# An attention and mixture-of-experts layer: the main loop rewritten by pairs of heads, with row-grouped score matmuls and plain float32 expert blocks

## The chip, the cores and the metric

One Trainium2 chip, one of its cores. The metric is the time on the device of one execution, in microseconds (us). Engines: PE is TensorE (PEld its weight loads), DVE is VectorE, ACT is ScalarE, POOL is GpSimd, SP is SyncE, which issues most DMAs.

## The reference

The input x is 8 x 512 tokens of 128 numbers. It is normalised, then goes two ways, and the layer returns `x + s * g`:

```
xn = layernorm(x)
# s: attention, 16 query heads of 8 on 8 key/value heads of 8, full softmax over 512 keys
scores = einsum('bsnd,btnd->bnst', q4, k4) / sqrt(8);  a_dot = softmax(scores) @ v4
a_mem  = (elu(q) @ memory) / (elu(q) @ memory_norm)
s = a_dot * (1 - w) + a_mem * w            # w = sigmoid(memory_weight)
# g: 8 experts of 128 -> 512 -> 128, the best 2 of each token by xn @ router_w.T
h = gelu(xn @ w1[e].T + b1[e]);  y[e] = h @ w2[e].T + b2[e]
g = silu(sum over the 2 experts of softmax(top logits) * y[e])
return x + s * g
```

All in float32.

## The kernel before, in words

**Front (all engines, up to some 86 us).** x is loaded by batch (8 batches of 4 tiles of 128 tokens), normalised, turned, and multiplied with the value and router weights. DVE picks the two experts of each token and gives each (token, expert) a slot in `x_slots` in DRAM, so that the slots of an expert are together in halves of 256; POOL scatters the rows of xn with their gate there (line 455, 64 indirect DMAs). q and k are split into a high part (fp32r) and a low part, written to DRAM (`q_rows`, `k_rows`) and read back stacked: a head takes 26 rows of a quadrant of 32 (high, low, high parts and two rows for the maxima).

**The loop (`unit_loop`).** There are 32 units: a unit is 4 query heads (j = 0 to 3) of one batch. For a unit and each of 4 chunks c of 128 queries or keys and each head j there is

- a score matmul for the maximum: 128 queries by 512 keys (line 925, `scores`), and a DVE reduction to the negated maximum (line 739, `maxima`);
- a score matmul the other way, 128 keys by 512 queries (line 913, `probabilities`), in which the two extra rows subtract the maximum, and the exp on ACT (line 563, `exps`);
- for each chunk, the sums of probabilities times values: four matmuls of 32 columns each on 128 x 32 groups of the array (line 937, `sums`), over all four chunks into one bank of PSUM.

The keys stand in `k_zero` with one head's 32 rows in each of four copies and zeros in the other rows, so every score matmul uses all 128 rows. Score banks: two for the maxima (0, 1) and two for the exps (4, 5), four in stages without expert blocks, one matmul to a bank. Between maxima and probabilities of a unit the 16 maxima of a token are turned on PE (line 988), split by DVE into m_hi and m_lo (lines 751, 753) and put by two DMAs of SP into rows 24 and 25 of the quadrants of `q_stack` (line 386). Step t works on the maxima of unit t, the probabilities of unit t-1, the output of unit t-2 (transposes at line 1008, DVE lines 769 to 777), and from step 4 on one of 20 expert blocks of 512 slots (two halves, each with its own expert).

**An expert block** runs in three passes for precision: POOL splits the weights into high and low parts (lines 469, 472), ACT and DVE the rows, DVE and POOL the hidden values (lines 801, 804, 476). The hidden part takes 24 matmuls of 256 columns (lines 953 to 955), Gelu on ACT in 8 instructions (line 598) between two loads of the ACT table (lines 593, 601), the result 24 more (lines 971 to 973), a bias, 4 transposes, the gate, and a store to `y_slots`. The matmuls of the block are put by hand between score matmuls so that PE does not wait for the ACT and DVE steps.

**End.** When all blocks are stored POOL gathers each token's two rows (line 487, 64 indirect DMAs, the second 32 adding), ACT takes Silu of them in step 31, ahead of the exps of the last unit, and DVE multiplies and adds x in the last step (lines 827, 829).

The order on each engine is the program order; all waits are on semaphores. SP's queue is one: queries two units ahead, keys by pairs of units, weights and rows of the next block, the rows of maxima, and the stores.

Of the kernel before, what the change touches and what calls it, by code (L numbers as in the profile page):

```python
# [33 lines left out]
U32 = mybir.dt.uint32  # L34
# [19 lines left out]
XW = DM + 1  # L54
# [14 lines left out]

C_IDENT, C_BELOW, C_ONES = 0, P, 2 * P  # L70
# [3 lines left out]
C_ALL = C_KONE + 1  # L74
# [14 lines left out]
def unit_loop(eng, step):  # L89

    first, last = 8, 20
    for t in range(first):
        step(t, t, lambda k: (t + k) // 4, lambda k: (t + k) // 2)
    with eng.Fori(0, (last - first) // 4) as i:
        for s in range(first, first + 4):
            step(s, i * 4 + s, lambda k: i + (s + k) // 4, lambda k: i * 2 + (s + k) // 2)
    for t in range(last, STEPS):
        step(t, t, lambda k: (t + k) // 4, lambda k: (t + k) // 2)  # L100
# [6 lines left out]
def has_block(n):  # L107
    return 0 <= n < BLOCKS


def no_block(st):

    return not (has_block(st - FIRST_BLOCK) or has_block(st - FIRST_BLOCK - 1))


def score_bank(u, n):

    return (4, 5, 2, 3)[n % 4] if no_block(u + 1) else 4 + n % 2


def max_bank(u, n):

    return n % 4 if u == 0 else n % 2


def build(nc, x, wq, wk, wv_router, mem_block, mem_weight, w_experts, b_experts, consts_in, out):
    ctx = ExitStack()
    with ctx:
# [3 lines left out]
        def sem(name):  # L132
# [4 lines left out]
        y_slots = nc.dram_tensor("y_slots", [BLOCKS * BS, DM], F32, kind="Internal").ap()  # L137
# [15 lines left out]
        k_one = consts[:, C_KONE:C_KONE + 1]  # L153
        xs = sb("xs", [P, TILES, DM])
# [14 lines left out]
        warm = sb("warm", [P, 2])  # L169
        stats = sb("stats", [P, TILES, 6])  # L170
# [8 lines left out]
        k_zero = sb("k_zero", [P, 2, 4, SEQ], F32R)  # L179
# [21 lines left out]
        h_lo = sb("h_lo", [P, FT, BS], F32R)
# [48 lines left out]
        k_in = [sem("k_in0"), sem("k_in1")]  # L250
# [6 lines left out]
        block_in = [sem("block_in0"), sem("block_in1")]  # L257
        w_hi_ready, w_split = sem("w_hi_ready"), sem("w_split")
        xt_psum, x_hi_ready, x_lo_ready = sem("xt_psum"), sem("x_hi_ready"), sem("x_lo_ready")
        h_psum, h_ready, h_hi_ready, h_lo_ready, h_lo_pool = (  # L260
            sem(k) for k in ("h_psum", "h_ready", "h_hi_ready", "h_lo_ready", "h_lo_pool"))
        y_psum, y_copied, yt_psum, yt_ready, y_stored = (
            sem(k) for k in ("y_psum", "y_copied", "yt_psum", "yt_ready", "y_stored"))
        gathered = [sem("gathered0"), sem("gathered1")]
        x_again, silu_ready, fin_ready, stored = (sem(k) for k in ("x_again", "silu_ready", "fin_ready", "stored"))
# [14 lines left out]
        def _(sp):  # L280
            sp.dma_start(consts[:], consts_in).then_inc(in_w, 16)
            for b in range(BATCH):
                sp.dma_start(xs[:, b * TPB:(b + 1) * TPB, :], x_view[:, b]).then_inc(in_x[b], 16)
                if b == 1:
                    for dst, src in ((wvr[:], wv_router), (mw[:], mem_weight.partition_broadcast(P)), (wqp[:], wq),
                                     (memb[:], mem_block), (wkp[:], wk)):
                        sp.dma_start(dst, src).then_inc(in_w, 16)
            sp.wait_ge(setup, 1)
            for n in range(BLOCKS):
                sp.dma_start(x_slot_blocks[n],  # L290
                             q_stack[:].bitcast(F32).rearrange("p j s -> p (j s)")[:, 0:4 * XW]
                             .rearrange("p (h w) -> p h w", h=2))\
                  .then_inc(zeros_stored, 16)
# [17 lines left out]
            def load_queries(st, u):  # L311

                for j in range(4):
                    for row, n in ((0, DH), (DH, HL + 2)):
                        sp.dma_start(q_stack[32 * j + row:32 * j + row + n, st % 4, :].bitcast(F32),
                                     q_rows[bass.ds(u * 4 + j, 1), 0:n].rearrange("a r s -> (a r) s"))\
                          .then_inc(q_in[st % 4], 16)

            def load_keys(sp_pair, pair):

                for j in range(4):
                    for row, n in ((0, HL), (HL, DH)):
                        sp.dma_start(k_zero[32 * j + row:32 * j + row + n, sp_pair % 2, j, :].bitcast(F32),
                                     k_rows[bass.ds(pair * 4 + j, 1), 0:n].rearrange("a r s -> (a r) s"))\
                          .then_inc(k_in[sp_pair % 2], 16)

            def expert(k):
                return sp.value_load(expert_of[0:1, k:k + 1] if isinstance(k, int) else expert_of[0:1, bass.ds(k, 1)],
                                     min_val=0, max_val=EXPERTS - 1)

            def load_block(st, n, experts):
                for h, e in enumerate(experts):
                    sp.dma_start(w_raw[:, h], w_experts[bass.ds(e, 1)].rearrange("a p w -> p (a w)"))\
                      .then_inc(block_in[(st - FIRST_BLOCK) % 2], 16)
                    sp.dma_start(bias[:, (st - FIRST_BLOCK) % 2, h, :],
                                 b_experts[bass.ds(e, 1)].rearrange("a p w -> p (a w)")).then_inc(block_in[(st - FIRST_BLOCK) % 2], 16)
                if st == FIRST_BLOCK:
                    for k in range(2):
                        sp.wait_ge(scattered[k], 16 * TILES)
                sp.dma_start(x_rows[:, (st - FIRST_BLOCK) % 2].rearrange("p (h q) d -> p h (q d)", h=2),  # L340
                             x_slot_blocks[n] if isinstance(n, int) else
                             x_slot_blocks[bass.ds(n, 1)].rearrange("a p h w -> p (a h) w")).then_inc(block_in[(st - FIRST_BLOCK) % 2], 16)

            def step(st, t, batch, half):

                if has_unit(st + 2):
                    if st >= 2:
# [833 lines left out]
```

## Time and profile before

| | |
|---|---|
| runs | 700.56 us median of 3 (698.99 to 702.5) |
| the profiled execution | span 699.5 us; the page has no other time of its own |
| PE, PEld, DVE, ACT, POOL busy | 621.1, 376.5, 552.3, 476.9, 385.4 us |
| instructions | 12,292 |
| DMA | 70.02 MB, 100 GB/s in the mean |
| granted TensorE clock | 0.958 in the mean |

The span runs from the first to the last instruction of one execution. Busy time of PE is modelled at the ends of matmuls, so the distance from start to start says more than a duration. A group of the page gives a line, its operation with output and inputs, how often it ran, its busy time, the mean of one, and the idle time of its engine ahead of it with what ended that.

### The profile page before, as it was taken

How to read it: one execution, taken by the hardware profiler on the slowest of the kernel's cores; microseconds unless marked ns; L12 is line 12 of the kernel's file. 1: busy time of each engine (PE TensorE's matmuls, PEld its weight loads, DVE VectorE, ACT ScalarE, POOL GpSimd, SP SyncE). 2: the span in 40 equal slices, each digit the busy share in tenths (PEclk: the TensorE clock that was granted, in tenths of full speed). 3: DMA queues.
4: the chain of work that ended last, by engine and by line, in shares of the span. 5: the costliest groups of instructions: out<-in, count | busy, mean ns of one | idle time of the engine just before them, and what ended most of it. 6: DMA issues, size and time to landing. Idle time of an engine off the chain costs nothing.

```text
span 699.5 us, 12292 instructions
## 1 busy us (share of the span) xinstructions
PE 621.1 (89%) x3524; PEld 376.5 (54%) x3524; DVE 552.3 (79%) x1114; ACT 476.9 (68%) x930; POOL 385.4 (55%) x284
## 2 busy tenths in 40 slices
PE   0846589997999999999999999999999999999945
PEld 0723344445666666666666666666666644444412
DVE  5686688765888888888888888888888878888816
ACT  4625316664878788877878887787888756666664
POOL 4427757535355664445566444556654427778840
PEclk9969859998999999999999999999999999999987
DMA  8927642223373133433323333332333012234213
GB/s 245 238 59 217 172 139 69 63 90 100 113 211 92 56 95 101 116 104 97 90 57 94 99 115 104 97 95 63 93 92 116 29 38 77 77 51 60 36 23 120
DMA packets 59371, 70.02 MB, mean 100 GB/s; under 512 B 14528, under 2 KB 43456, under 8 KB 59328
## 3 DMA queue, kind: packets, MB, share of 16 engines
q1 hardware_dynamic: 51648, 61.07, 30.5%
q0 software_dynamic: 7680, 8.43, 5.7%
q8 instruction: 20, 0.33, 0.2%
q14 instruction: 23, 0.19, 0.1%
HBM read 45.28 MB, written 23.67 MB: 99 GB/s over the span
## 4 chain that ended last, share of the span: by engine, by line
PE 57%; DVE 14%; POOL 12%; issue 6%; DMA 5%; SPq 3%; ACT 1%; DVEq 0%; POOLq 0%; ACTq 0%
PE ps L925 13%; PE ps L913 11%; POOL xs L487 11%; PE ps L937 10%; DVE neg_max L739 5%; PE ps L953 3%; PE ps L971 3%; PE ps L972 3%; PE ps L973 3%; PE ps L954 3%; PE ps L955 3%; DMA k_rows<-k_split 2%; DVE att L777 1%; PE ps L1077 1%; PE ps L1072 1%
## 5 line engine op out<-in xcount | busy, mean ns | idle before, releaser
L739 DVE TENSOR_REDUCE neg_max<-ps 128x1 f32<-128x512 f32 x512 | 333.5, 684 | 74.2 <-PE ps L925 73.6
L563 ACT ACTIVATE probs<-ps 128x512 f32<-128x512 f32 x512 | 277.6, 604 | 151.6 <-PE ps L913 150.7
L925 PE MATMUL ps<-k_zero,q_stack 128*128 128x512 f32 x512 | 218.0, 439 | 11.8 <-DVE neg_max L739 9.5
L913 PE MATMUL ps<-q_stack,k_zero 128*128 128x512 f32 x512 | 209.6, 429 | 15.5 <-ACT probs L563 10.3
L476 POOL TENSOR_TENSOR h_lo<-scratch,h_hi 128x512 fp32r<-128x512 f32 x40 | 51.7, 1292 | 175.5 <-DVE h_hi L801 175.5
L913 PEld LDWEIGHTS ps<-q_stack,k_zero 128*128 128x128 f32 x512 | 97.9, 192 | 91.3 <-ACT probs L563 73.1
L925 PEld LDWEIGHTS ps<-k_zero,q_stack 128*128 128x128 f32 x512 | 98.9, 195 | 76.5 <-DVE neg_max L739 60.6
L937 PE MATMUL ps<-probs,v_pair 128*32 128x512 f32 x1024 | 136.9, 607 | 0.7 <-ACT probs L563 0.7
L472 POOL TENSOR_TENSOR w_lo<-scratch,w_hi 128x1024 fp32r<-128x1024 f32 x40 | 95.5, 2387 | 3.1
L487 POOL DMA_INDIRECT xs<-y_slots,slots x64 | 80.1, 1252 | 20.5 <-issue 18.8
L469 POOL TENSOR_TENSOR w_hi<-scratch,consts 128x1024 fp32r<-128x1024 f32 x40 | 76.7, 1918 | 21.5 <-DMA scratch<-x_slots 18.6
L598 ACT ACTIVATE scratch<-ps,bias 128x256 f32<-128x256 f32 x160 | 64.5, 470 | 15.8 <-PE ps L955 13.7
L455 POOL DMA_INDIRECT x_slots<-xn,slots x64 | 62.9, 983 | 19.8 <-issue 18.9
L801 DVE CAST h_hi<-scratch 128x512 fp32r<-128x512 f32 x80 | 47.5, 594 | 0.0
L953 PE MATMUL ps<-x_hi,w_hi 128*128 128x256 f32 x160 | 47.0, 294 | 0.0
L971 PE MATMUL ps<-h_hi,w_hi 128*128 128x256 f32 x160 | 46.7, 292 | 0.0
L972 PE MATMUL ps<-h_lo,w_hi 128*128 128x256 f32 x160 | 45.7, 286 | 0.0
L973 PE MATMUL ps<-h_hi,w_lo 128*128 128x256 f32 x160 | 45.6, 285 | 0.0
L954 PE MATMUL ps<-x_lo,w_hi 128*128 128x256 f32 x160 | 45.0, 281 | 0.0
L955 PE MATMUL ps<-x_hi,w_lo 128*128 128x256 f32 x160 | 44.9, 281 | 0.0
L937 PEld LDWEIGHTS ps<-probs,v_pair 128*32 128x32 f32 x1024 | 20.2, 108 | 42.6 <-issue 31.5
L953 PEld LDWEIGHTS ps<-x_hi,w_hi 128*128 128x128 f32 x160 | 30.1, 188 | 17.7 <-ACT scratch L598 16.8
(113 smaller groups left out, 692.6 us busy)
## 6 DMA issues: line engine op xcount, KB each, us to landing
scratch<-in_w_experts SPq DMA_DIRECT2D x40, 512.0 KB, 3.6
x_slots<-q_stack SPq DMA_DIRECT2D x20, 258.0 KB, 7.4
scratch<-x_slots SPq DMA_DIRECT2D x20, 258.0 KB, 4.5
y_slots<-scratch SPq DMA_DIRECT2D x20, 256.0 KB, 2.2
q_stack<-q_rows SPq DMA_DIRECT2D x128, 36.0 KB
q_rows<-q_split SPq DMA_DIRECT2D x16, 256.0 KB
xs<-in_x SPq DMA_DIRECT2D x8, 256.0 KB, 5.0
k_rows<-k_split SPq DMA_DIRECT2D x16, 128.0 KB
```

The costliest lines, as they stand in the source:

```text
L469: pool.tensor_tensor(w_hi[:, :, w], w_raw[:, :, w], ones[:, 0:1].unsqueeze(2).to_broadcast([P, 2, FF]), ALU.mult).then_inc(w_hi_ready, 1)
L472: pool.tensor_tensor(w_lo[:, :, w], w_raw[:, :, w], w_hi[:, :, w].bitcast(F32), ALU.subtract)\
L487: pool.indirect_dma_start(out=xs[:, t, :], out_offset=None, in_=y_slots, in_offset=bass.IndirectOffsetOnAxis(ap=slots[:, k, t:t + 1], axis=0),
L563: A.activation(probs[:, n % 8, :], ps[:, score_bank(st, n), :], ACT.Exp, scale=SCALE).then_inc(p_ready, 1)
L739: V.tensor_reduce(neg_max[:, st % 2, 4 * j + c:4 * j + c + 1], ps[:, max_bank(st, n), :], AX.X, ALU.max, negate=True).then_inc(max_ready, 1)
L913: T.matmul(ps[:, score_bank(st, n), :], k_zero[:, (st // 2) % 2, j, P * c:P * (c + 1)], q_stack[:, st % 4, :], start=True, stop=True).then ...
L925: T.matmul(ps[:, max_bank(st, n), :], q_stack[:, st % 4, P * c:P * (c + 1)], k_zero[:, (st // 2) % 2, j, :], start=True, stop=True).then_i ...
L937: ins = T.matmul(ps[32 * j:32 * j + 32, 6, :], v_pair[:, (st // 2) % 2, c, VW * j:VW * j + 32], probs[:, 4 * (c % 2) + j, :], start=(c == ...
L953: T.matmul(ps[:, 2 + f % 2, r], w_hi[:, h, w], x_hi[:, r], start=True, stop=False)
L971: T.matmul(ps[:, 2, r], w_hi[:, h, w], h_hi[:, f, r], start=(f == 0 and h == 0), stop=False)
L972: T.matmul(ps[:, 2, r], w_hi[:, h, w], h_lo[:, f, r], start=False, stop=False)
L973: ins = T.matmul(ps[:, 2, r], w_lo[:, h, w], h_hi[:, f, r], start=False, stop=(f == FT - 1 and h == 1))
```

## The change

The loop over steps becomes a straight list of slots k from -11 to 257, the same list on each engine. Slot k works on pair k: one chunk c and two heads (j0, j0+1) of unit k // 8, and ahead of it on the maxima of pair k + 11. Expert blocks start at slot 21 and then every 10 slots: rows turned at offset 0, the four hidden parts at 2, 4, 6 and 8, Gelu at 11, result at 21. The sums are in even slots; the maxima of a unit are turned in slot 8u - 3, its output in slot 8u + 9.

- Score matmuls take 32 rows (`q_stack[r]`, `k_rot[r]`), a head's own; `k_zero` with its zeros goes. Two for the maxima go to banks 0 and 1 (in the eleven slots of the front in turn 0, 1 and 2, 3) and two for the exps to banks 2 and 3.
- One DVE reduction reads two banks, one exp reads two banks.
- Expert matmuls are plain float32: hidden part f is two matmuls of 256 columns, the result 16 of 128 columns with the hidden values as the stationary operand, so that it comes out by token and needs no transposes. The bias of the hidden part is added by DVE, Gelu is one ACT instruction over 4 x 512, the exp table comes back with one small instruction. Weights come in two buffers of two parts.
- Rows carry a token number beside their gate; POOL multiplies the result by the gate and scatters it to `y_tokens`, from which plain DMAs load it by batch at slots 230 and 238. Silu is computed as y/2 (1 + tanh(y/2)), with gates halved, from slot 240 on. The residual x is read from `xs`, which stays.
- POOL adds the output of a unit to `att`; in the front POOL sets `pads` first and waits for the weights before its other memsets; ACT fills `k_rot` in one instruction.

```diff
+PAIRS = UNITS * 8
+LEAD = 11
+LAST = PAIRS + 2
+MOE_FIRST, MOE_STEP = 21, 10
+RELOAD, FINAL = 230, 240
...
+def max_bank(i):
+    return 2 * (i % 2) if i < LEAD else 0
...
 # on PE
+            def scores(k):
+                i = k + LEAD
+                if has_pair(i):
...
+                    if i >= LEAD:
+                        pe.wait_ge(max_ready, i)
+                    elif i >= 2:
+                        pe.wait_ge(max_ready, i - 1)
+                if has_pair(k):
+                    if k % 8 == 0:
+                        pe.wait_ge(m_rows, 32 * (k // 8 + 1))
+                    if k >= 1:
+                        pe.wait_ge(p_ready, k)
+                if has_pair(i):
+                    u, c, j0 = pair_at(i)
+                    for j in (j0, j0 + 1):
+                        r = slice(32 * j, 32 * j + 32)
+                        T.matmul(ps[:, max_bank(i) + j - j0, :], q_stack[r, u % 4, P * c:P * (c + 1)],
+                                 k_rot[r, u // 2 % 3, :], start=True, stop=True).then_inc(s_psum, 1)
+                if has_pair(k):
+                    u, c, j0 = pair_at(k)
+                    for j in (j0, j0 + 1):
+                        r = slice(32 * j, 32 * j + 32)
+                        T.matmul(ps[:, 2 + j - j0, :], k_rot[r, u // 2 % 3, P * c:P * (c + 1)],
+                                 q_stack[r, u % 4, :], start=True, stop=True).then_inc(st_psum, 1)
+            def hidden(n, f):
...
+                for h in range(2):
+                    r = slice(HS * h, HS * (h + 1))
+                    ins = T.matmul(ps[:, 6 + f % 2, r], w1[:, n % 2, h, P * f:P * (f + 1)], x_cols[:, r], start=True, stop=True)
+            def result(n):
+                pe.wait_ge(gelu_ready, n + 1)
...
+                for f in range(FT):
+                    for q in range(4):
+                        r = slice(P * q, P * (q + 1))
+                        ins = T.matmul(ps[:, 7, r], h_f32[:, n % 2, f, r], w2[:, n % 2, q // 2, P * f:P * (f + 1)],
+                                       start=(f == 0 and q == 0), stop=(f == FT - 1 and q == 3))
+            def slot(k):
+                scores(k)
...
 # ACT
+            def slot(k):
+                n = gelu_at(k)
+                if n is not None:
+                    act.wait_ge(h_ready, 4 * (n + 1))
+                    h = h_f32[:, n % 2].rearrange("p f s -> p (f s)")
+                    A.activation(h, h, ACT.Gelu).then_inc(gelu_ready, 1)
+                    A.activation(warm[:, 0:1], eps[:], ACT.Exp)
+                if has_pair(k):
+                    c, j = k // 2, 2 * (k % 2)
+                    act.wait_ge(st_psum, 2 * (k + 1))
...
+                    A.activation(probs[:, 4 * (c % 2) + j:4 * (c % 2) + j + 2, :], ps[:, 2:4, :], ACT.Exp, scale=SCALE)\
+                     .then_inc(p_ready, 1)
 # DVE
+            def slot(k):
+                i = k + LEAD
+                if has_pair(i):
+                    u, c, j = pair_at(i)
+                    bank = max_bank(i)
+                    dve.wait_ge(s_psum, 2 * (i + 1))
...
+                    V.tensor_reduce(neg_max[:, u % 2, 4 * j + c:4 * j + c + 5:4], ps[:, bank:bank + 2, :], AX.X, ALU.max,
+                                    negate=True).then_inc(max_ready, 1)
...
+                nf = hidden_at(k)
+                if nf is not None:
+                    n, f = nf
+                    dve.wait_ge(h_psum, 4 * n + f + 1)
...
+                    V.tensor_tensor(h_f32[:, n % 2, f, :]..., ps[:, 6 + f % 2, :]..., bias[...], ALU.add).then_inc(h_ready, 1)
 # SP
+            def slot(k):
+                u = unit_at(k, -3)
+                if u is not None:
+                    maxima_rows(u)
+                u = unit_at(k, 0)
+                if u is not None and u >= 1 and has_unit(u + 3):
+                    sp.wait_ge(st_psum, 16 * u)
+                    load_queries(u + 3)
+                    if u % 2 == 0 and has_unit(u + 4):
+                        load_keys(u // 2 + 2)
 # POOL
+            def result_rows(n):
+                pool.wait_ge(y_ready, n + 1)
+                pool.tensor_copy(y_ids[:, n % 2, :], x_rows[:, n % 4, :, TOKEN]).then_inc(y_ids_ready, 1)
+                pool.tensor_tensor(y_rows[:], y_rows[:], x_rows[:, n % 4, :, GATE:GATE + 1].to_broadcast([P, 4, DM]),
+                                   ALU.mult).then_inc(y_gated, 1)
...
+                for q in range(4):
+                    pool.indirect_dma_start(out=y_tokens, ...)
```

## Rows read from the trace of the kernel before

**Rows 1.** The page: busy time by engine, and the chain that ended last.
```profile
PE 621.1 (89%) x3524; PEld 376.5 (54%) x3524; DVE 552.3 (79%) x1114; ACT 476.9 (68%) x930; POOL 385.4 (55%) x284
...
PE 57%; DVE 14%; POOL 12%; issue 6%; DMA 5%; SPq 3%; ACT 1%; DVEq 0%; POOLq 0%; ACTq 0%
```

**Rows 2.** Windows: stretch, busy PE, PEld, DVE, ACT, POOL, PEclk, DMA share, GB/s.
```profile
53.00:80.00 27.00, 16.54 (x68) 7.88 (x68) 19.61 (x39) 15.48 (x30) 20.60 (x22) 1.00 0.69 203
...
86.00:95.00 9.00, 8.53 (x16) 4.19 (x15) 8.59 (x15) 0.00 (x0) 3.79 (x6) 0.50 0.59 181
...
300.00:400.00 100.00, 98.55 (x623) 65.71 (x620) 84.07 (x143) 80.32 (x159) 54.17 (x32) 1.00 0.32 95
```

**Rows 3.** Timeline of the end: start us, duration us, engine, line, operation.
```profile
667.08 2.64 ACT L563 ACTIVATE probs<-ps 128x512 f32<-128x512 f32 x5 [1.24 <-PE ps L913]
...
681.26 1.06 ACT L563 ACTIVATE probs<-ps 128x512 f32<-128x512 f32 x2
...
691.17 1.06 PE L937 MATMUL ps<-probs,v_pair 128*32 128x512 f32 x8 [0.45 <-ACT probs L563]
```

**Rows 4.** Groups by line: count, busy us, mean ns, idle before.
```profile
L563 ACT ACTIVATE probs<-ps 128x512 f32<-128x512 f32 x512 | 277.6, 604 | 151.6 <-PE ps L913 150.7
...
L472 POOL TENSOR_TENSOR w_lo<-scratch,w_hi 128x1024 fp32r<-128x1024 f32 x40 | 95.5, 2387 | 3.1
...
L487 POOL DMA_INDIRECT xs<-y_slots,slots x64 | 80.1, 1252 | 20.5 <-issue 18.8 <-DMA xs<-y_slots,slots 1.6
...
L953 PE MATMUL ps<-x_hi,w_hi 128*128 128x256 f32 x160 | 47.0, 294 | 0.0
```

**Rows 5.** Timeline: maxima of the first unit, and a weight load behind one.
```profile
86.41 9.66 DVE L739 TENSOR_REDUCE neg_max<-ps 128x1 f32<-128x512 f32 x16 [0.88 <-PE ps L925]
...
87.15 0.29 PEld L925 LDWEIGHTS ps<-k_zero,q_stack 128*128 128x128 f32 x1 [0.22 <-DVE neg_max L739]
```

**Rows 6.** Timeline: a score matmul that waited, the next one, its maximum.
```profile
596.45 0.50 PE L925 MATMUL ps<-k_zero,q_stack 128*128 128x512 f32 x1
...
596.79 0.40 PE L913 MATMUL ps<-q_stack,k_zero 128*128 128x512 f32 x1
...
596.99 0.69 DVE L739 TENSOR_REDUCE neg_max<-ps 128x1 f32<-128x512 f32 x1 [0.73 <-PE ps L925]
```

**Rows 7.** Groups by line and shape, for what an element costs on DVE and ACT.
```profile
L782 DVE TENSOR_TENSOR scratch<-ps,scratch 128x512 f32<-128x512 f32 x20 | 13.8, 692 | 9.0 <-PE ps L1077 9.0
...
L771 DVE TENSOR_TENSOR o_tmp<-ps,rden 128x128 f32<-128x128 f32 x32 | 9.3, 292 | 1.1
...
L598 ACT ACTIVATE scratch<-ps,bias 128x256 f32<-128x256 f32 x160 | 64.5, 470 | 15.8 <-PE ps L955 13.7
...
L514 ACT ACTIVATE k_zero<-k_zero,consts 32x1024 fp32r<-32x1024 f32 x4 | 4.6, 1145 | 0.1
```

**Rows 8.** Timeline: the sums, between a score matmul and the next weight load.
```profile
337.79 0.40 PE L925 MATMUL ps<-k_zero,q_stack 128*128 128x512 f32 x1
...
338.11 1.06 PE L937 MATMUL ps<-probs,v_pair 128*32 128x512 f32 x8
...
339.11 0.19 PEld L913 LDWEIGHTS ps<-q_stack,k_zero 128*128 128x128 f32 x1 [0.84 <-ACT probs L563]
```

**Rows 9.** Timeline: plain float32 matmuls of 130 and of 512 columns.
```profile
53.46 1.16 PE L896 MATMUL ps<-memb,scratch 128*128 128x130 f32 x8 [0.67 <-DVE scratch L726]
...
54.46 1.02 PE L879 MATMUL ps<-xnT,wqp 128*128 128x512 f32 x2
```

**Rows 10.** Timeline, ACT: the way back from Gelu to exp.
```profile
332.05 1.28 ACT L601 ACT_TABLE_LOAD   x1
...
333.46 1.07 ACT L563 ACTIVATE probs<-ps 128x512 f32<-128x512 f32 x2
```

**Rows 11.** Timeline: the low part of the maxima, and the matmul behind it.
```profile
668.22 0.28 DVE L753 TENSOR_TENSOR m_lo<-ps,m_hi 16x128 fp32r<-16x128 f32 x1
...
670.81 0.76 PEld L913 LDWEIGHTS ps<-q_stack,k_zero 128*128 128x128 f32 x4 [0.89 <-DMA q_stack<-m_lo]
```

More of the change, by code:

```diff
@@ L86, in front_loop, with pair_at @@
         step(b, b, b // 2)
[L89 to L100, printed above, removed]
+def pair_at(i):
+    return i // 8, i % 8 // 2, 2 * (i % 2)
@@ L249, in build @@
         q_in = [sem(f"q_in{k}") for k in range(4)]
[L250 removed]
+        k_in = [sem(f"k_in{k}") for k in range(3)]
         s_psum, max_ready = sem("s_psum"), sem("max_ready")
@@ L327, in expert @@
             def expert(k):
[L328 to L337, printed above, removed]
+                return sp.value_load(expert_of[0:1, k:k + 1], min_val=0, max_val=EXPERTS - 1)
@@ L507, in _ @@
+            for k in range(LAST):
+                slot(k)
+            for b in range(BATCH - 1):
+                r = slice(b * TPB, (b + 1) * TPB)
+                pool.wait_ge(f_prod, b + 1)
+                pool.tensor_tensor(att[:, r, :], att[:, r, :], xs[:, r, :], ALU.add).then_inc(fin_ready, 1)
         @block.scalar
@@ L511, in _ @@
             act.wait_ge(setup, 4)
-            for j in range(4):
-                r = slice(32 * j, 32 * j + 32)
-                A.activation(k_zero[r, :, j, :], k_zero[r, :, j, :].bitcast(F32), ACT.Identity, bias=k_one[r])\
-                    .then_inc(ones_set, 1)
+            A.activation(k_rot[:], k_rot[:].bitcast(F32), ACT.Identity, bias=k_one).then_inc(ones_set, 1)
             act.wait_ge(var_ready, 1)
@@ L615, in _ @@
+            for k in range(LAST):
+                slot(k)
         @block.vector
@@ new lines, in _ @@
+            for k in range(-LEAD, LAST):
+                slot(k)
+            part = unit_columns(UNITS - 1)
+            dve.wait_ge(o_ready, UNITS)
+            dve.wait_ge(att_ready, UNITS - 1)
+            V.tensor_tensor(part, part, o_tmp[:], ALU.add).then_inc(att_last, 1)
+            dve.wait_ge(att_last, 1)
+            product(BATCH - 1)
+            dve.wait_ge(f_prod, BATCH)
+            r = slice((BATCH - 1) * TPB, TILES)
+            V.tensor_tensor(att[:, r, :], att[:, r, :], xs[:, r, :], ALU.add).then_inc(fin_last, 1)
@@ new lines, in slot @@
+            def slot(k):
+                scores(k)
+                u = unit_at(k, -3)
+                if u is not None:
+                    turn_maxima(u)
+                u = unit_at(k, 9)
+                if u is not None:
+                    turn_output(u)
+                n = block_at(k, 0)
+                if n is not None:
+                    turn_rows(n)
+                nf = hidden_at(k)
+                if nf is not None:
+                    hidden(*nf)
+                uc = sums_at(k)
+                if uc is not None:
+                    sums(*uc)
+                n = result_at(k)
+                if n is not None:
+                    result(n)
@@ L1122, in _ @@
             pe.wait_ge(mem_used, BATCH)
-            pe.wait_ge(k_in[0], ROWS_IN)
-            pe.wait_ge(q_in[0], ROWS_IN)
-            scores(0, 0, range(4))
-            unit_loop(pe, step)
+            for k in range(-LEAD, LAST):
+                slot(k)
 def kernel(**inputs):
```

790 lines of the change are left out of this document (299 added, 491 removed).

## The prediction, made before the changed kernel ran

> **What bounds the kernel now.** I began with the page. TensorE is busy 89% of the span of 699.5 us, VectorE 79%, ScalarE 68%, and the chain that ended last lies on PE for 57% of the span and on POOL for 12% [rows 1]. A stage of the loop then shows what stands behind the averages [rows 2]: from 300 to 400 us, where score work and expert blocks run together, PE has 98.55 of 100 us, DVE 84 and ACT 80. TensorE bounds the loop. A second cost is at the end: ACT stops for the gathered expert rows and the exps of the last unit begin again only at 681.26 us, though the exps before stopped at 669.7 [rows 3]: 11.6 us. The load that the change reshapes is 1,024 score matmuls of 512 columns (two to each maximum and exp), 512 maxima, 512 exps of 604 ns, and 960 small expert matmuls in six lines of 160 [rows 4].
>
> **The change, part by part.** A unit is now eight slots of one pair of heads, 256 slots in all, on a front of 11 slots that have only a maximum. In a slot TensorE waits for the last maximum and for the last exp, then issues two score matmuls S (for DVE) and two transposed ones ST (for ACT), each on 32 rows of the array. S has one pair of banks from slot 0 on and ST another, so nothing is double buffered: a slot is a round trip, and its length is the whole question.
>
> (a) The round trip. All pieces are from rows. A reduction ends 0.05 to 0.06 us before the weight load that it released (86.41 + 0.69 against 87.15) [rows 5]. A weight load that had to wait costs 0.11 us (the matmul behind it is shown with 0.50 for 0.40), and the DVE reduction starts 0.54 us after it, so 0.43 us after the matmul really begins [rows 6]. The next full matmul starts 0.23 us after that one [rows 6].
> Reduction of 1,024 elements: 16 of 512 take 9.66 us, a period of 0.60 [rows 5], and one alone 0.69 [rows 6]; from 128 to 512 elements a PSUM operation grows from 0.29 to 0.69 us, 1.04 ns an element [rows 7]; so 0.69 + 0.53 = 1.22 us. Exp of 1,024: two ACT instructions with a bias take 470 ns at 256 elements and 1,145 at 1,024, 0.88 ns an element [rows 7], so 0.60 [rows 4] + 0.44 = 1.04 us.
> Row-grouped matmuls are not in the trace. I take four weight loads in a row (0.11 us each) with each matmul starting as its weights are in, all four overlapping. The nearest row is the column-grouped sums: eight instructions of 512 columns in four column groups have the next matmul's weight load 1.00 us after them (338.11 to 339.11) [rows 8], where eight one after the other at 0.23 would take 1.8. Then S is readable at 0.22 + 0.43 and ST at 0.44 + 0.43. Round trip over DVE: 0.06 + 0.65 + 1.22 = 1.93. Over ACT: 0.06 + 0.87 + 1.04 = 1.97. I take 1.97 us. Bounds: with weight loads for nothing behind the first, 0.06 + 0.11 + 0.43 + 1.22 = 1.82; with matmuls that do not overlap, 0.06 + 0.11 + 3 x 0.23 + 0.43 + 1.04 = 2.33. PE's own work fits: scores 0.65, the sums 1.0 in every second slot and 0.1 at each change of grouping (337.79 + 0.21 to 338.11 [rows 8]) give 1.85.
> The Trainium skill (TensorEngine Tiling (Array Packing), Key Properties) says that a change of tiling mode drains TensorE, which speaks against a loop that changes from row groups to column groups and back in each slot. The row above has that drain at 0.1 us, under the round trip, so by rule and row alike the sum stays.
>
> (b) Slots 0 to 244: 245 x 1.97 = 483 us. The last 11 have no S and no maximum: 0.06 + 0.22 + 0.43 + 1.04 = 1.75, together 19 us.
>
> (c) Expert blocks. The three-pass matmuls and the splits of weights and hidden values go (the low halves of the weights alone are 95.5 us of POOL [rows 4]); PE was bound by the first, so this is real work gone. Plain float32: a product over 512 columns takes 1.02 less some 0.17 of lag, 0.85 us [rows 9], so the four hidden parts cost 0.85 us each in slots without sums: hidden in the round trip. The result is 32 instructions of 128 columns at 0.12 (eight of 130 in 1.16) [rows 9], 3.9 us, in the slot of the Gelu.
> The Gelu is what ACT can no longer hide. It is one instruction of 2,048 elements: the 0.60 of 512 [rows 4] and 1,536 x 0.88 ns, some 1.93 us. With a table load (1.28 and 0.03 to the next instruction) and the way back (1.41 from the load to the next exp [rows 10]) it holds the exp back by 4.65 us. The old kernel did the same loads and PE had other work meanwhile; now PE's next scores wait for that exp. A slot becomes 4.65 + 1.04 + 0.03 in place of 1.97: 3.75 more, 20 times, 75 us. PE in that slot: 0.65 + 1.1 + 3.9 + 0.1 = 5.75, level with ACT: 0.2 each, 4 us.
>
> (d) Other DVE work has a shadow of 1.97 - 1.22 = 0.75 us in each slot. Bias add 0.69 [rows 7], turned maxima 2 x 0.28 and a wait, output 0.26 + 0.29 and a wait: each alone is free, but all sit in odd slots. Of the 100 odd slots with blocks 80 have a bias add and half of those the other too: 40 x (0.66 + 0.6 - 0.75) = 20 us.
>
> (e) The rows of maxima must be in q_stack three slots after they are turned: m_lo is done at 668.50 and its reader starts at 670.81, 2.3 us on [rows 11]. From the slot's start 0.65 + 1.22 + 0.05 + 0.61 + 2.3 = 4.8 against 3 x 1.97 = 5.9: covered by 1.1 us; if SP's 16 loads of the same stage stood ahead, up to 0.5 us x 32. SP now issues 16 loads in slot 8u and none before slot 8u + 5 but at 8u - 2, so I take nothing. POOL: y is scattered at the block (four indirect stores at 1.25, 5 us in 20) and the 64 gathers of 80 us leave the end [rows 4]: the 11.6 us go. Silu as tanh needs no table load.
>
> (f) Front. POOL's memsets now stand behind the weights' arrival, but k_rot is 1,536 wide and not 4,096, and ACT fills it in one instruction of 1,536 elements (1.145 + 0.45 = 1.6 us) and not in four of 1.145 [rows 7]: about 0.5 us later in all. The eleven maxima of the lead start at 86.4 [rows 5]; slot 0 needs m_lo of unit 0: its eight pairs of maxima are done at 86.4 + 8 x 1.13 = 95.5, one more goes ahead of the turned ones (1.2 + 0.6), and landing takes 2.3 to 2.8 at the half clock: 100 to 100.6, with the 0.5 from above 101.1. TensorE is at half clock there [rows 2]: 5 us over the first slots.
>
> (g) End. From the last sums at 691.17 to the end of the span at 699.5 it is 8.3 us [rows 3], the same chain as after the change; the finish of the other batches collides with two maxima, 1 us.
>
> **Sum:** 101.1 + 483 + 19 + 75 + 4 + 20 + 5 + 1 + 8.3 = 716.4 us of span, 17 over 699.5. The median of the runs is 700.56, 1.1 above that span, so about 717; I say 716. In words: PE's 98% go, and a round trip with two tables' loads takes its place. (A measurement of this kernel can tell about 0.5%, 3.5 us, from no change.)
>
> **Rivals.** *One: the round trip is over DVE and shorter, 1.82 us*, because the second to fourth weight load runs under what comes before. For it: a weight load elsewhere hides behind matmuls [rows 6]. Against: here all four stand behind a wait. Then 245 x 1.82 = 446, 11 x 1.64 = 18, Gelus 20 x 3.9 = 78, collisions 40 x 0.66 = 26: 101.1 + 446 + 18 + 78 + 26 + 4 + 5 + 1 + 8.3 = 687. It decides the sign: at 1.90 us a slot the sum is 699. This is the case on the other side. The Trainium skill (TensorE: Matmul & The Clock Gate, Measured speedup vs the span model) has four row-grouped matmuls of 512 columns 3.07 times as fast as four in turn; that points to this case or mine, and no row here shows it. 0.30.
> *Two: row groups don't overlap*, slot 2.33: 571 + 21, Gelus 20 x 3.4 = 68, collisions 6, so 785. For it: no row-grouped matmul in the trace; against: the column groups do overlap [rows 8]. 0.12.
> *Three: the clock falls* where no blocks run, some 55 slots. There PE has 2.3 us of work in 3.94, 58%. For the full clock: from 53 to 80 us PE was busy 16.5 of 27 us, 61%, at 1.00. Against: from 86 to 95 us it showed 8.5 in 9 and stayed at 0.50, 1.2 GHz in place of 2.4 [rows 2]. At half clock an even slot is 1.33 + 0.1 + 2.0 = 3.4 and an odd one 2.6: 55 x 1.03 = 57 us more, 773. 0.12.
> My case has 0.46.
>
> **How the numbers follow.** Faster by over 0.5% (under 697): 0.28, nearly all of rival one. Within: 0.13 (0.11 of mine, for slots of 1.89 to 1.92, and 0.02). Slower: 0.35 of mine, 0.12 and 0.12: 0.59. My case alone spans 697 to 740. The range must reach rival one and rival two's edge: 676 to 786.
>
> **What would show it.** Right: maxima at a period near 1.97 us in block-free stages, PE waiting for ACT probs in them, DVE idle 0.6 to 0.75 a slot; 20 gaps of some 4.7 us between exps; PE busy far under 89%, the reduction near 1.2 and exp near 1.04 us; last ACT exp 8 us before the end. Wrong: a maxima-to-maxima period of 1.82 or 2.33, a clock of 0.5 in the loop, PE waiting for DMA m_lo in slots 8u, or a Gelu that costs under 3 us of slot.

## The result, and the profile after

The changed kernel takes 728.8 us (median of 4 runs, 728.2 to 731.1) against 700.7 in the same session: a ratio of 1.04, 95% interval 1.037 to 1.043, so 28 us slower. The profiled execution has a span of 727.3 us.

The page of the changed kernel, the lines that answer to [rows 1, 4] (the slices of PE and of its clock are one fortieth of the span each):

```profile
PE 540.4 (74%) x3444; PEld 264.0 (36%) x3444; DVE 475.6 (65%) x768; ACT 419.1 (58%) x467; POOL 218.7 (30%) x270
...
PE   0847536777788878888888788888788888776674
...
PEclk9969755779799999999999999999999999987755
...
DVE 39%; PE 29%; ACT 12%; issue 11%; SPq 5%; DMA 3%; POOL 1%; ACTq 0%; DVEq 0%; POOLq 0%
...
L634 ACT ACTIVATE probs<-ps 128x1024 f32<-128x1024 f32 x256 | 261.8, 1023 | 248.1 <-PE ps L935 248.1
L783 DVE TENSOR_REDUCE neg_max<-ps 128x2 f32<-128x1024 f32 x256 | 312.3, 1223 | 118.5 <-PE ps L929 115.9
L929 PE MATMUL ps<-k_rot,q_stack 32*128 32x512 f32 x512 | 139.9, 543 | 132.0 <-DVE neg_max L783 105.8
```

No engine bounds this kernel. PE fell from 89% to 74%, DVE from 79% to 65%, ACT from 68% to 58%; the chain now alternates between DVE and PE, which wait for each other (118.5 us before the maxima, 132.0 before the scores). The windows of the changed kernel, same columns as [rows 2]:

```profile
101.00:145.00 44.00, 24.43 (x126) 6.51 (x126) 20.75 (x23) 15.86 (x17) 27.39 (x30) 0.58 0.22 64
145.00:200.00 55.00, 41.58 (x247) 16.16 (x247) 37.07 (x44) 32.48 (x34) 1.86 (x5) 0.81 0.27 75
...
300.00:400.00 100.00, 82.77 (x583) 44.89 (x581) 65.52 (x81) 67.42 (x69) 23.17 (x31) 0.97 0.31 87
...
640.00:700.00 60.00, 40.98 (x243) 13.88 (x243) 36.53 (x43) 29.72 (x33) 20.65 (x23) 0.73 0.30 84
```

The loop with blocks is not where the time was lost: from 200 to 600 us the old kernel has 325 exps of one head (line 563) and 18 table loads of each kind, the new one 169 of two heads (line 634, so 338) and 17 blocks. Counted from exp to exp, the 192 slots from 31 to 222 took 462.6 us and the same exps of the old kernel 471.3. It was lost in the stages without blocks: the first 31 slots took 66.0 us for 54.1, the last 32 took 75.7 for 63.3 (the old kernel's wait of 11.6 us for the gathered rows is in its 63.3). At the start the old kernel does a unit of eight pairs in 14.0 us (its exps of two units at 121.45 and 135.47), the new one in 8 x 1.85 = 14.8 at best, and in 19 where TensorE stands at half its clock (slots of 2.14 and 2.59 in turn). And it was lost ahead of slot 0: the first exp comes at 111.58 in place of 101.31. The rest, 2.4 us, lies behind the last exp.

**A plain slot** in the timeline of the changed kernel (start, duration, engine, line, shapes, idle time before and what ended it):

```profile
340.41 0.18 PEld L929 LDWEIGHTS ps<-k_rot,q_stack 32*128 32x128 f32 x2 [1.58 <-DVE neg_max L783]
340.41 0.50 PE L929 MATMUL ps<-k_rot,q_stack 32*128 32x512 f32 x2 [0.67 <-DVE neg_max L783]
340.42 0.18 PEld L935 LDWEIGHTS ps<-q_stack,k_rot 32*128 32x128 f32 x2
340.42 0.50 PE L935 MATMUL ps<-q_stack,k_rot 32*128 32x512 f32 x2
340.85 0.73 PEld L976 LDWEIGHTS ps<-x_cols,scratch 128*128 128x128 f32 x4 [0.25 <-issue]
...
340.98 1.23 DVE L783 TENSOR_REDUCE neg_max<-ps 128x2 f32<-128x1024 f32 x1 [0.62 <-PE ps L929]
341.05 1.02 ACT L634 ACTIVATE probs<-ps 128x1024 f32<-128x1024 f32 x1 [1.16 <-PE ps L935]
...
342.26 0.18 PEld L929 LDWEIGHTS ps<-k_rot,q_stack 32*128 32x128 f32 x2 [0.68 <-DVE neg_max L783]
```

All four matmuls start within 0.01 us. DVE begins 0.57 us after them, takes 1.23, and PE begins again 0.05 after that: 340.41 to 342.26, 1.85 us. ACT, 0.07 later and 0.2 shorter, isn't on the path.

**A Gelu slot** of the same kernel:

```profile
345.07 1.02 ACT L634 ACTIVATE probs<-ps 128x1024 f32<-128x1024 f32 x1 [1.15 <-PE ps L935]
345.99 0.58 ACT L647 COPY x_cols<-ps 128x512 f32<-128x512 f32 x1
...
346.59 1.28 ACT L627 ACT_TABLE_LOAD   x1
...
347.72 3.84 PE L989 MATMUL ps<-scratch,h_f 128*128 128x128 f32 x32
347.88 1.91 ACT L627 ACTIVATE h_f<-h_f 128x2048 f32<-128x2048 f32 x1
...
349.81 1.28 ACT L628 ACT_TABLE_LOAD   x1
...
351.11 0.20 ACT L628 ACTIVATE warm<-eps 128x1 f32<-128x1 f32 x1
351.22 1.01 ACT L634 ACTIVATE probs<-ps 128x1024 f32<-128x1024 f32 x1
```

From exp to exp it is 6.15 us (345.07 to 351.22), and 6.14 to 6.17 in 19 of the 20 Gelu slots. The last one, which has no rows of a next block to copy ahead of its table load, takes 5.67.

**The start of slot 0** in the same timeline:

```profile
97.06 2.82 SPq L388 DMA_DIRECT2D k_rot<-k_rows  x8
...
99.37 0.28 DVE L792 TENSOR_TENSOR m_lo<-ps,m_hi 16x128 fp32r<-16x128 f32 x1
...
99.92 5.38 SPq L380 DMA_DIRECT2D q_stack<-q_rows  x16
...
105.35 2.82 SPq L388 DMA_DIRECT2D k_rot<-k_rows  x8
...
108.21 0.60 SPq L434 DMA_DIRECT2D q_stack<-m_hi  x1
108.85 0.56 SPq L434 DMA_DIRECT2D q_stack<-m_lo  x1
...
110.69 0.79 PE L929 MATMUL ps<-k_rot,q_stack 32*128 32x512 f32 x2 [10.69 <-DMA q_stack<-m_lo]
```

m_lo is done at 99.65, but its DMA is issued at 108.85, behind 32 loads (11 us of SP's queue) that nobody needs yet. PE stands still for 10.69 us.

### The profile page after: what moved, and what is told of

Read it like the earlier page. It is cut to its first block, busy times and chain, and to the rows that moved or that the text cites. A ratio compares the mean times of both kernels' runs of the same rounds, so it can differ in the third digit from the quotient of the medians.

```text
span 727.3 us, 10649 instructions
## 1 busy us (share of the span) xinstructions
PE 540.4 (74%) x3444; PEld 264.0 (36%) x3444; DVE 475.6 (65%) x768; ACT 419.1 (58%) x467; POOL 218.7 (30%) x270
## 4 chain that ended last, share of the span: by engine, by line
DVE 39%; PE 29%; ACT 12%; issue 11%; SPq 5%; DMA 3%; POOL 1%; ACTq 0%; DVEq 0%; POOLq 0%
DVE neg_max L783 28%; PE ps L929 14%; PE ps L1001 6%; DVE h_f L809 4%; PE ps L989 4%; ACT h_f L627 3%; ACT probs L634 2%; ACT L628 2%; ACT L627 2%; DMA k_rows<-k_split 2%; SPq L380 1%; PE ps L877 1%; SPq L388 1%; SPq L368 1%; PE ps L935 1%
## 5 line engine op out<-in xcount | busy, mean ns | idle before, releaser
L634 ACT ACTIVATE probs<-ps 128x1024 f32<-128x1024 f32 x256 | 261.8, 1023 | 248.1 <-PE ps L935 248.1
L783 DVE TENSOR_REDUCE neg_max<-ps 128x2 f32<-128x1024 f32 x256 | 312.3, 1223 | 118.5 <-PE ps L929 115.9
L929 PE MATMUL ps<-k_rot,q_stack 32*128 32x512 f32 x512 | 139.9, 543 | 132.0 <-DVE neg_max L783 105.8
L935 PE MATMUL ps<-q_stack,k_rot 32*128 32x512 f32 x512 | 140.9, 546 | 4.0 <-ACT probs L634 3.9
L543 POOL DMA_INDIRECT y_tokens<-y_rows,y_ids x80 | 78.2, 977 | 33.5 <-issue 18.3
L976 PE MATMUL ps<-x_cols,scratch 128*128 128x256 f32 x320 | 87.3, 396 | 0.0
L989 PEld LDWEIGHTS ps<-scratch,h_f 128*128 128x128 f32 x640 | 77.8, 202 | 22.2 <-issue 22.2
L989 PE MATMUL ps<-scratch,h_f 128*128 128x128 f32 x640 | 81.6, 288 | 0.0
L976 PEld LDWEIGHTS ps<-x_cols,scratch 128*128 128x128 f32 x320 | 55.0, 192 | 14.1 <-issue 9.8
L809 DVE TENSOR_TENSOR h_f<-ps,bias 128x512 f32<-128x512 f32 x80 | 54.2, 678 | 1.0 <-PE ps L976 1.0
```

The lines of the kernel that those rows point to most:

```text
L543: pool.indirect_dma_start(out=y_tokens, out_offset=bass.IndirectOffsetOnAxis(ap=y_ids[:, n % 2, q:q + 1], axis=0), in_=y_rows[:, q, :], in ...
L634: A.activation(probs[:, 4 * (c % 2) + j:4 * (c % 2) + j + 2, :], ps[:, 2:4, :], ACT.Exp, scale=SCALE)\
L783: V.tensor_reduce(neg_max[:, u % 2, 4 * j + c:4 * j + c + 5:4], ps[:, bank:bank + 2, :], AX.X, ALU.max, negate=True).then_inc(max_ready, 1)
L809: V.tensor_tensor(h_f32[:, n % 2, f, :].rearrange("p (h s) -> p h s", h=2), ps[:, 6 + f % 2, :].rearrange("p (h s) -> p h s", h=2), bias[: ...
L929: T.matmul(ps[:, max_bank(i) + j - j0, :], q_stack[r, u % 4, P * c:P * (c + 1)], k_rot[r, u // 2 % 3, :], start=True, stop=True).then_inc( ...
L935: T.matmul(ps[:, 2 + j - j0, :], k_rot[r, u // 2 % 3, P * c:P * (c + 1)], q_stack[r, u % 4, :], start=True, stop=True).then_inc(st_psum, 1)
```

## The experiments

The theory after these views: the change is slow by its round trip (one maximum and one exp at a time, nothing to fill the wait), by the Gelu in that round trip, by the order of SP's loads at the start, and by a clock that falls where no blocks run. Ratios are to the kernel before, timed in turn with each.

**1. The loads at the start behind the rows of maxima.**

```diff
-            load_keys(1)
-            for u in range(2, 4): load_queries(u)
-            load_keys(2)
             for k in range(-LEAD, LAST):
                 slot(k)
+                if k == -3:
+                    load_keys(1); load_queries(2); load_queries(3); load_keys(2)
```

> The changed kernel with one thing moved: SP loads queries 2 and 3 and key pairs 1 and 2 behind slot -3 (behind the rows of maxima of unit 0) and not ahead of all slots. Theory (SP's order): in the changed kernel the rows of maxima are issued at 108.2 us behind 32 loads though they are ready at 99.7, and slot 0 starts at 110.7. Then slot 0 starts near 102 to 103 us and the whole is shorter by 7 to 9 us, 720 to 722. Rival: the loads are only late elsewhere (slot 5 waits for queries 2 and key pair 1), and less than 3 us is won, 726 to 729.

721.9 us (720.0 to 722.7), ratio 1.0285 (1.0247 to 1.0323): 6.8 us less. Its timeline has slot 0 at 103.40 and a wait of 2.21 us (m_lo was done at 100.85 in it, 1.2 us later than in the changed kernel):

```profile
101.57 0.55 SPq L434 DMA_DIRECT2D q_stack<-m_lo  x1
...
103.40 0.79 PE L930 MATMUL ps<-k_rot,q_stack 32*128 32x512 f32 x2 [2.21 <-DMA q_stack<-m_lo]
```

The 7.3 us that slot 0 came earlier are nearly all in the total: the stall was real and nothing gave it back.

**2. Score matmuls over all 128 rows** (the row groups undone, the rest kept). Each score then sums four heads, so this version leaves the heads' own scores out; the scale of the exp, not shown, is a thousand times smaller to keep the values finite.

```diff
-    T.matmul(ps[:, ...], q_stack[r, u % 4, ...], k_rot[r, ...])
+    T.matmul(ps[:, ...], q_stack[:, u % 4, ...], k_rot[:, ...])
```

> The changed kernel with its score matmuls on all 128 rows in place of a head's 32 (this sums four heads; the exp has a scale a thousand times smaller so that the values stay finite; the probabilities are left out as such). Theory (row groups overlap, and the round trip is what counts): the four follow each other at 0.23 us, the ST pair is readable 0.5 us later, a slot goes from 1.85 to 2.3 to 2.4 us, the whole to 810 to 840 us, less some 10 us where more PE work keeps the clock at full. Rival (PE has room in the slot, so it is hidden): under 30 us more, up to 757.

808.0 us (807.2 to 808.7, 2 runs), ratio 1.152 (1.147 to 1.157). A slot in its timeline:

```profile
338.83 0.70 PE L929 MATMUL ps<-k_rot,q_stack 128*128 128x512 f32 x2 [0.21 <-ACT probs L634]
339.14 0.42 PEld L935 LDWEIGHTS ps<-q_stack,k_rot 128*128 128x128 f32 x2
339.36 0.63 PE L935 MATMUL ps<-q_stack,k_rot 128*128 128x512 f32 x2
...
340.03 1.02 ACT L634 ACTIVATE probs<-ps 128x1024 f32<-128x1024 f32 x1 [1.35 <-PE ps L935]
...
341.20 0.70 PE L929 MATMUL ps<-k_rot,q_stack 128*128 128x512 f32 x2 [0.23 <-ACT probs L634]
```

2.37 us a slot, over ACT, the second pair of scores 0.53 us behind the first. Row groups are worth 0.52 us a slot in this loop. And the clock was full at the end too (1.00 from 200 to 700 us), in slots in which PE had more to do.

**3. Filler matmuls in the slots without blocks:** two float32 matmuls of constants.

```diff
+            def fill(k):
+                if k % 2 == 1 and (-3 <= k < MOE_FIRST - 1 or k > 226):
+                    for h in range(2):
+                        T.matmul(ps[:, 7, HS * h:HS * (h + 1)], ident, consts[:, 0:HS], start=True, stop=True)
             for k in range(-LEAD, LAST):
                 slot(k)
+                fill(k)
```

> The changed kernel with two float32 matmuls of 256 columns of constants into an unused bank in every odd slot from -3 to 19 and from 227 on: as much PE work as an expert block's hidden part, nothing reads it. Theory (the clock falls because PE has too little work in a slot without blocks): the granted clock of 115 to 155 us and of 640 to 700 us rises from 0.6 and 0.7 to near 1, slots there go from 2.1 to 2.6 us to 1.85, and the whole is 12 to 22 us shorter, 707 to 717. Rival (the clock there has another cause, or the added work costs what it gives): clock as before and 727 to 745 us.

718.0 us (717.1 to 718.7), ratio 1.0242 (1.0208 to 1.0276): 10.8 us less by doing more. Its windows:

```profile
101.00:145.00 44.00, 30.20 (x183) 12.78 (x182) 23.96 (x25) 19.40 (x20) 26.40 (x28) 0.84 0.26 75
...
640.00:700.00 60.00, 49.97 (x291) 20.61 (x290) 40.63 (x48) 35.40 (x40) 23.52 (x23) 0.91 0.30 85
```

0.58 became 0.84, 0.73 became 0.91, and nearly all slots are 1.85 us from slot 3 on. The gain is a little under the 12 I had as the least. Beyond 1.85 us each, the first 31 slots cost 3.1 us where they had cost 8.7, and the last 32 cost 8.8 for 16.5; of these 13.3 us, 2.9 went again behind the last exp, from whose start to the end of the span it is 14.3 us in place of 11.4.

**4. Tanh in the Gelu's place**, so that no table is loaded.

```diff
-    A.activation(h, h, ACT.Gelu).then_inc(gelu_ready, 1)
+    A.activation(h, h, ACT.Tanh).then_inc(gelu_ready, 1)
```

> The changed kernel with Tanh in place of Gelu in the expert blocks (the Gelu is left out): no ACT table loads in the loop. Theory (in the Gelu's slot PE's own 5.3 us of scores, sums and result stand right behind ACT's 6.1): only 0.6 to 0.9 us of each of 19 slots is won, 11 to 18 us in all, 709 to 717, and the slot then waits for PE. Rival (ACT alone is what the slot waits for): two loads of 1.28 us, 20 times, 51 us less, 673 to 680.

711.3 us, ratio 1.016 (1.011 to 1.022); its four runs scatter from 703.2 to 715.3. The exps in its timeline are 3.29 us apart in the slot of the Tanh and 3.76 in the next, 7.05 for the two where it was 7.91 (6.15 and 1.76): of 2.56 us of loads 0.86 come back (the small exp is still there), since TensorE's result (3.84 us) is just behind. Two table loads are not what a block costs.

```profile
332.73 1.02 ACT L634 ACTIVATE probs<-ps 128x1024 f32<-128x1024 f32 x1 [1.00 <-PE ps L935]
...
336.02 1.02 ACT L634 ACTIVATE probs<-ps 128x1024 f32<-128x1024 f32 x1
339.78 1.02 ACT L634 ACTIVATE probs<-ps 128x1024 f32<-128x1024 f32 x1 [2.73 <-PE ps L935]
```

**5. Maxima and exps on one bank each**, everything else of the change kept.

```diff
-    dve.wait_ge(s_psum, 2 * (i + 1))
-    V.tensor_reduce(neg_max[...], ps[:, bank:bank + 2, :], ...)
+    for jj in range(2):
+        dve.wait_ge(s_psum, 2 * i + jj + 1)
+        V.tensor_reduce(neg_max[...], ps[:, bank + jj, :], ...)
 # the same on ACT; on PE each S and each ST waits for its own bank
```

> The changed kernel with maxima and exps on one bank each again (512 of each, two to a slot), the rest of the change as it is: each score matmul waits only for the reduction or exp that read its own bank, so that PE fills one bank while DVE or ACT reads the other. Theory (the loop is bound by the round trip of 0.63 us between DVE or ACT and PE, in which both stand, because a slot's two banks are freed at once): the round trip goes under the other bank's work, a slot without other PE work falls to 1.2 to 1.35 us, one with sums or a hidden part to 1.5 to 1.75, the Gelu slots stay near 6; the whole 640 to 690 us. Rival (two instructions in place of one cost more than they free: 0.1 us more of DVE and ACT in each slot, and PE's row groups no longer go four at a time): 728 to 770 us.

695.8 us (691.2 to 700.0), ratio 0.993 (0.988 to 0.998): 33 us less than with two banks, at the cost of 512 more instructions (256 reductions and 256 exps). Its window of 300 to 400 us and its timeline:

```profile
300.00:400.00 100.00, 98.13 (x631) 51.89 (x629) 74.48 (x133) 76.54 (x119) 24.12 (x35) 1.00 0.34 99
```

```profile
302.19 2.56 DVE L786 TENSOR_REDUCE neg_max<-ps 128x1 f32<-128x512 f32 x4
...
302.92 0.50 PE L929 MATMUL ps<-k_rot,q_stack 32*128 32x512 f32 x1
302.92 0.18 PEld L941 LDWEIGHTS ps<-q_stack,k_rot 32*128 32x128 f32 x1
302.93 0.50 PE L941 MATMUL ps<-q_stack,k_rot 32*128 32x512 f32 x1
...
303.52 0.49 PE L929 MATMUL ps<-k_rot,q_stack 32*128 32x512 f32 x1
```

While one bank is read the other is filled: DVE's reductions stand back to back (x4 in 2.56 us), and TensorE is the bound again at 98%, with less to do than before the change (busy 599.1 us in all, where [rows 1] has 621.1).

**6. One bank and the loads moved** (5 with 1).

> The kernel with one bank to each maximum and exp, and with the loads of SP behind the first rows of maxima. Theory: the 7 us that the order of SP gave alone come off again, 633 to 683 us and 5 to 8 us under the kernel with one bank alone. Rival: with faster slots SP's loads come late at slot 5 and give it back, within 2 us of it.

Its runs scattered from 681.8 to 766.2 us, median 692.4, and give no ratio. The first exp comes at 105.03 where experiment 5 has 109.01, so slot 0 lost its stall; but the granted clock of the profiled execution was 0.50 from 101 to 145 us, where experiment 5 had 0.64. What the order of the loads is worth here stays open from this run.

**7. One bank, loads moved, filler** (5 with 1 and 3).

> The same with the filler matmuls in the slots without blocks. Theory of the clock: faster slots give PE more work per us by themselves, so the clock stays up more without filler, and the filler brings less than the 11 us that it brought alone: between 6 us less and 4 us more than without. Rival (the clock needs the filler as before): 10 us or more off.

671.2 us (669.0 to 675.9), ratio 0.959 (0.955 to 0.962): 24.6 us less than experiment 5, for the two edits together. I had thought that TensorE with 98% would need no filler, and that was wrong. The 98% are of the stage with blocks; before and behind it the granted clock of experiment 5 stood at 0.64 (101 to 145 us) and 0.57 (640 us to the end), and here it is 0.88 and 0.94:

```profile
101.00:145.00 44.00, 43.82 (x244) 19.29 (x243) 33.67 (x60) 26.26 (x49) 26.91 (x30) 0.88 0.34 95
...
640.00:700.00 60.00, 18.31 (x98) 8.30 (x98) 14.75 (x18) 14.01 (x27) 13.73 (x9) 0.94 0.12 36
```

**8. The copy to x_cols behind the exp of the Gelu's slot** (two banks, as in the change).

```diff
 # on ACT
-                n = block_at(k, 0)
+                n = block_at(k, 1)
                 if n is not None:
                     ...
                     A.copy(x_cols[:], ps[:, 6, :]).then_inc(x_cols_ready, 1)
```

> The changed kernel with one step moved on ACT: the copy of the turned rows to x_cols goes from the slot just ahead of the Gelu to the end of the Gelu's slot, behind its exp; TensorE's order stays. Theory: the copy's 0.58 us stands between the exp and the table load and is paid in each of 20 Gelu slots, which become 5.6 to 5.7 us in place of 6.15: 9 to 10 us less, 719 to 720 us against 728.8. Rival: TensorE is as late as ACT in that slot (sums and result end only 0.2 us ahead of the exp's weight load), or the copy now delays the next exp or hidden part; then the pair of slots stays at 7.9 and the time stays within 2 us of 728.8.

716.9 us (715.6 to 721.4, 6 runs), ratio 1.0239 (1.0217 to 1.0262): 11.8 us less for one index. In its timeline the table load follows the exp and the Gelu slot is 5.67 us (339.35 to 345.02), 0.48 less, 9.1 in the 19 that had the copy ahead of them; the rest, 2.9, is in the slots behind a Gelu, of which two took over 2.4 us where it had been seven.

```profile
339.35 1.02 ACT L634 ACTIVATE probs<-ps 128x1024 f32<-128x1024 f32 x1 [1.00 <-PE ps L935]
340.39 1.28 ACT L627 ACT_TABLE_LOAD   x1
...
345.02 1.01 ACT L634 ACTIVATE probs<-ps 128x1024 f32<-128x1024 f32 x1
...
345.92 0.58 ACT L647 COPY x_cols<-ps 128x512 f32<-128x512 f32 x1
```

**9. Two banks, loads moved, filler** (1 with 3).

> The changed kernel with its two-bank slots, the loads moved (as in e1) and the filler matmuls (as in e3). Theory: the two causes are apart, so the gains add: 728.8 - 6.8 - 10.8 = 711 us. With it the worth of one bank a time among repaired ends is 711 - 671 = 40 us, against 33 without the repairs. Rival: the filler's gain at the start hangs on the slow first 8 us of the kernel as it was; then the two together give no more than 13 us, 716.

711.6 us (710.6 to 712.6), ratio 1.0147 (1.0132 to 1.0163). The two gains add: 6.8 + 10.8 = 17.6, measured 17.2. So with both ends repaired one bank at a time is worth 711.6 - 671.2 = 40 us (39 by the two ratios). If the gain of experiment 8 adds as well, two banks with all the other repairs come to 711.6 - 11.8 = 700 us, level with the kernel before; this is an estimate, that version was not run.

**10. All four repairs** (7 with 8).

> The fastest version so far (maxima and exps a bank at a time, loads moved, filler matmuls; 671.2 us) with the copy to x_cols behind the exps of the Gelu's slot. Theory: TensorE has 98 of 100 us there and the copy's 0.58 us was partly covered by its result; 0 to 8 us less, 663 to 671. Rival: the copy was on the path as in the two-bank kernel: 10 us less, 661.

663.8 us (661.2 to 665.6), ratio 0.946 (0.944 to 0.948): 37 us under the kernel before and 65 under the change as it was. By the medians the copy gave 7.4 us here, by the ratios, each to the kernel before timed in turn, some 9. With two banks it was 11 to 12; the intervals overlap, so that TensorE's work covers a part of the copy here is not shown. A block with its ten slots takes 21.8 us (Gelus from 185.47 to 577.23, 18 periods), where experiment 7 had 22.2 and the change 23.8.

## Why the prediction came out as it did

The forecast of 716 us with slots by round trip, slower than before, was my own case and not a rival; the measured 728.8 lies 1.8% above it, inside the range. The total hides errors that partly cancel, and the sign is in part luck. The prediction itself has 687 us for slots of 1.82 us and 699 for 1.90, so for the measured 1.85 some 692, faster than before. That the kernel came out slower comes from four costs that I had at nothing or nearly so: the loads ahead of slot 0, the copy ahead of the Gelu, the clock, and the last block's result. By the terms of the sum, the profiled execution against it:

| term | predicted | measured | |
|---|---|---|---|
| (f) slot 0 starts | 101.1 | 110.7 | +9.6 |
| (a, b) 255 slots at plain length | 483 + 17 = 500 | 255 x 1.85 = 472 | -28 |
| (c) Gelu slots beyond that | 75 + 4 = 79 | 89.5 | +10.5 |
| (f) first 31 slots beyond that, most of it half clock | 5 | 8.7 | +3.7 |
| (g) last 32 slots beyond that: clock, last result, finish | 1 | 16.5 | +15.5 |
| (d) collisions on DVE | 20 | 17.9 | -2.1 |
| (g) first matmul to exp, last exp to end | 10 | 0.9 + 11.4 = 12.3 | +2.3 |
| span | 716.4 | 727.3 | +11 |

**(a) The round trip was right in kind and 0.12 us too long.** Reduction 1.223 us and exp 1.023, predicted 1.22 and 1.04. What failed is "four weight loads in a row (0.11 us each)": they are in one another's shadow, ACT starts 0.07 us behind DVE and not 0.22, and so the trip closes over DVE: PE waits for the maximum, not for the exp, as I had among the signs of being right. Rival one had this (1.82 predicted, 1.85 measured), but its total of 687 did not come, as it had no more for the other terms than I had. Experiment 2 bounds it from the other side: 2.37 for rival two's 2.33, and 808 for its 785, with Gelu slots as long as ever. The Trainium skill (TensorE: Matmul & The Clock Gate, Measured speedup vs the span model) gives some 4 ns from one packed matmul to the next. The trace agrees (0.01 us over two pairs), and I should have weighed that against a row that was of column groups.

**(c) The Gelu.** Load, Gelu 1.91, load, way back: 4.65 us as predicted. Overlooked was that the rows of the next block are copied by ACT in the slot just ahead, 0.5 us in 19 of 20 slots; experiment 8 took exactly that away. With a slot of 1.85 and not 1.97 to subtract, each costs 0.12 more too; most of the slots behind it take 1.75 us, but seven take 2.5 to 2.9, and in the Gelu slot ahead of each of these the granted clock was at half for a while (0.5 from 322.3 to 325.7 us, ahead of the exp at 326.55). That TensorE is level with ACT there ("PE in that slot 5.75") is confirmed by experiment 4: without the loads the pair of slots got only 0.86 us shorter.

**(f) The start.** The step "landing takes 2.3 to 2.8" was right for the DMA and wrong for its place in the queue. I had looked for loads ahead of the rows in the loop (e), not at the 32 loads ahead of slot -11. Experiment 1 shows 6.8 us of it. The other 2.3 us (103.4 against 101.1) come before the DMA. My sum has m_lo done at 95.5 + 1.2 + 0.6 + 0.5 = 97.8; it was done at 99.65 in the changed kernel and at 100.85 in experiment 1, as the first maximum started at 88.88 and 90.07 where I had 86.9. From there to slot 0 experiment 1 took 2.55 us, inside my 2.3 to 2.8. The working also has a slip that hid part of this: 97.8 and 2.8 make 100.6, not 101.1.

**(d, e)** stand: between slot 31 and slot 222, 38 slots of 2.2 us and 14 of 2.0, and PE waits for m_lo once, in slot 0. The gap for the gathered rows [rows 3] is gone.

**(g) and rival three, the clock.** I gave it 0.12 as all or nothing. It came in part: from 101 to 145 us 0.58, from 640 to 700 us 0.73, with slots of 2.14 (odd) and 2.59 us (even, the sums take 1.93 for 1.06) in between some of 1.85. Not 3.4 and 2.6 as I had it. In an odd slot the path runs over DVE's reduction, which takes its 1.23 us at either clock. In an even one TensorE is the limit, but its four scores together took 0.73 us (650.46 to 651.19), where I had 1.33. Together 8.7 + some 11 us, and with experiment 3 the total fell by 10.8. The remaining 5.5 of the 16.5 are in slots 224 and 225 (5.19 and 3.98 us), and the sum has nothing for them. I had put each result in the slot of a Gelu, but the last block's has no Gelu beside it and takes 3.84 us of TensorE for itself. DVE then can't take it over until POOL has scattered the result before, and the next maximum stands behind:

```profile
643.00 3.84 PE L989 MATMUL ps<-scratch,h_f 128*128 128x128 f32 x32
...
648.58 0.69 DVE L817 TENSOR_TENSOR y_rows<-ps,b_rows 128x512 f32<-128x512 f32 x1 [5.21 <-DMA y_tokens<-y_rows,y_ids]
```

Rival three I had set aside on one row, a stage of 27 us at full clock [rows 2], and it did not carry over to this stage.

So "PE's 98% go, and a round trip takes its place" holds, and experiment 5 shows that it is the two-bank form that does it: the same arithmetic a bank at a time leaves TensorE at 98% and is as fast as before, without any repair of the ends. What the plain float32 blocks are worth by themselves no run shows.

## What to carry to other kernels

Merging two operations into one saves their overhead (a reduction of two banks 1.22 us, two of one bank 1.28 back to back), but if it empties the buffer that the producer fills, the loop becomes a round trip and no engine is busy: here it cost 33 to 40 us. When an engine's instruction stands in such a trip, look at everything that its queue holds just ahead of it and behind it; a copy moved by one slot was worth 12 us. And look at a queue's contents before the loop too: a wait is as long as what is queued ahead of its DMA.

## What the runs showed of the hardware

- Weight loads of matmuls in different row groups run together: 340.41 and 340.42 for all four, 0.18 us each; over all 128 rows the second pair's loads start 0.31 us after the first's (338.83, 339.14).
- From row groups to full or column-grouped matmuls TensorE's next weight load starts, at the full clock, 0.24 to 0.25 us after the last one ended ([0.25 <-issue] at 340.85). By the same measure the change from full to column groups took 0.36 in the kernel before ([0.36 <-issue] at 338.11), of which the prediction's 0.1 is the part behind the score matmul. Without a change of grouping that kernel's loads start while a matmul runs (matmul 337.53, next load 337.56). The Trainium skill (TensorEngine Tiling (Array Packing), Key Properties) has a drain at a change of tiling mode; the trace agrees. In a plain slot of the changed kernel it lies under DVE's 1.22 us.
- Added matmuls made the kernel faster by 10.8 us, as TensorE's clock stayed nearer to 2.4 than to 1.2 GHz. It had fallen there with no long gap ahead: in the changed kernel the matmul of slot 10 (131.00) is shown with 0.69 us, the one before it (129.15) with 0.50, and the waits ahead of the two are 0.35 and 1.34 us.
- A DVE reduction over PSUM costs 682 ns for 512 elements (experiment 5) and 1,223 for 1,024, so the second bank costs 541; an exp costs 596 (experiment 5) and 1,023.
